# Mixture stage of a decoder kernel: blocks in pairs, six row buffers, six weight places

**Profiler page.** How to read it: one execution, slowest core, us unless ns; L and a number is a source line. 1 busy time by engine, 2 the same in 40 slices (tenths; PEclk the granted TensorE clock), 3 DMA queues, 4 the chain that set the end, 5 groups by cost and what they waited for, 6 DMA issues and landing times. The chain is left out here.

```text
span 2292.5 us, 40418 instructions
## 1 busy us (share of the span) xinstructions
PE 2129.5 (93%) x14879; PEld 1542.9 (67%) x14879; DVE 1309.8 (57%) x2393; ACT 926.9 (40%) x1673; POOL 990.1 (43%) x858
## 2 busy tenths in 40 slices
PE   7989999788999998889999999788989999989999
PEld 7658877577888887643333333276767777758888
DVE  4753677647787878553333333587862666653333
ACT  2432322345454544236666666225543332232221
POOL 2524565456666655216666665354533101002221
PEclk9999999899999999999999999998999999989999
DMA  3011100221111110376666766530021001001110
GB/s 131 35 60 46 38 33 7 73 65 60 56 56 60 56 56 28 117 285 174 130 161 143 199 144 141 121 95 36 2 79 46 28 15 56 1 28 56 55 55 32
DMA packets 55246, 175.50 MB, mean 77 GB/s; under 512 B 8100, under 2 KB 8356, under 8 KB 49700
## 3 DMA queue, kind: packets, MB, share of 16 engines
q1 hardware_dynamic: 34996, 128.56, 16.3%
q0 software_dynamic: 17280, 38.94, 9.2%
q10 hardware_dynamic: 2784, 5.51, 0.7%
HBM read 158.69 MB, written 33.16 MB: 84 GB/s over the span
## 5 line engine op out<-in xcount | busy, mean ns | idle before, releaser
L2447 PE MATMUL bank<-m_ring,m_bT 128*64 x576 | 262.6, 598 | 0.9 <-issue 0.7
L2449 PE MATMUL bank<-m_upper,m_bT 128*64 128x512 f32 x576 | 262.6, 598 | 0.0
L2370 DVE SCALAR_TENSOR_TENSOR m_prod<-bank,m_slot_rows,m_silu 64x256 f32<-64x256 f32 x144 | 69.6, 483 | 263.3 <-ACT m_silu L2121 260.7
L2447 PEld LDWEIGHTS bank<-m_ring,m_bT 128*64 128x64 f32 x576 | 72.9, 136 | 136.4 <-issue 136.4
L2093 POOL DMA_INDIRECT m_sum<-m_yb,m_idx x72 | 102.8, 1428 | 129.6 <-DVE m_yb L2381 120.8
L1083 ACT ACTIVATE y_att_p_rows<-bank,y_att_n_top 112x375 f32<-112x375 f32 x128 | 71.6, 572 | 181.4 <-DVE y_att_n_top L1129 181.4
L2173 ACT ACTIVATE m_upper<-m_ring 128x1024 f32 x144 | 143.4, 1047 | 2.2 <-issue 2.0
L2475 PE MATMUL bank<-m_ring,m_aT 128*64 x288 | 135.4, 592 | 0.7 <-DVE m_aT L2387 0.7
L2477 PE MATMUL bank<-m_upper,m_aT 128*64 128x512 f32 x288 | 135.4, 592 | 0.0
L333 PE MATMUL bank<-f_lead_hi,f_w_hi 128*128 128x448 f32 x288 | 111.6, 388 | 13.6 <-POOL f_w_lo L1601 4.2
L2179 ACT ACTIVATE m_upper<-m_ring 128x1024 f32 x72 | 76.1, 1057 | 99.7 <-PE bank L2477 99.7
(11 more groups left out here) (484 smaller groups left out, 6228.8 us busy)
## 6 DMA issues: line engine op xcount, KB each, us to landing
m_ring<-in_m_w SPq DMA_DIRECT2D x32, 1536.0 KB
f_lead_raw<-in_f_wq SPq DMA_DIRECT2D x64, 256.0 KB, 2.6
z_raw<-in_z_w SPq DMA_DIRECT2D x7, 1536.0 KB, 6.5
f_att_wo_raw<-in_f_wo SPq DMA_DIRECT2D x16, 512.0 KB, 4.4
m_sum<-m_slot_rows SPq DMA_DIRECT2D x4, 2048.0 KB, 17.2
x_c_raw<-in_ctxT SPq DMA_DIRECT2D x8, 752.0 KB, 10.3
y_c_raw<-in_ctxT SPq DMA_DIRECT2D x8, 752.0 KB, 9.9
a_raw<-in_a_wqk SPq DMA_DIRECT2D x8, 256.0 KB, 2.8
```

The lines of the kernel that those rows point to most:

```text
L2447: pe.matmul(ps_gu[u % 2][0:HP, :], bT[:, n % 2, k, 0:HP], ring[:, bass.ds(slot + at, D)], start=(k == 0), stop=(k == KC - 1))
L2449: o = pe.matmul(ps_gu[u % 2][HP:P, :], bT[:, n % 2, k, HP:P], upper[:, n % 2, at:at + D], start=(k == 0), stop=(k == KC - 1))
```

**Timings so far.**

| what | value |
|---|---|
| time, median of 3 runs (lowest, highest) | 2292.34 us (2287.67, 2297.75) |
| the profiled execution's own time | 2294.26 us |
| its span | 2292.5 us |
| PE busy in the span | 2129.5 us (93%) |
| mixture, first block's first matmul | at 1021.3 us |
| mixture, last scatter's issue | at 1470.5 us |
| granted clock of PE, 1050 to 1450 us | 1.00 |
| PE busy from 1050 to 1450 us | 398.5 of 400 us |
| mean busy share of the DMA engines, 1050 to 1450 us | 0.53 to 0.74 in the eight stretches of 50 us |

**Reference program.**

```python
E, TOPK, I = 32, 8, 256
router_scores = sigmoid(t @ Wr)                       # t: 896 x 512
_, idx = top_k(router_scores + expert_bias, TOPK)
w = take_along_axis(router_scores, idx); w = w / sum(w)
wfull = zeros((T, E)).at[arange(T)[:, None], idx].set(w)
g = einsum('th,ehi->tei', t, Wg)
u = einsum('th,ehi->tei', t, Wu)
act = silu(g) * u
moe = einsum('tei,te,eih->th', act, wfull, Wd)
shared = silu(t @ Wsg) * (t @ Wsu) @ Wsd
return resid + moe + shared
```

**Change tried.** Constants: `NR` 4 to 6, `RING` 5 to 6. PE takes two blocks together: gate and up of n and n+1, down of n-2 and n-1, rows of n+4 and n+5, products of n and n+1. Rows are gathered four ahead. GpSimd issues two gathers and then the scatters of two blocks. ACT copies the upper down weights of both blocks at the end of a pair; DVE copies both transposed products with one instruction. The shared unit `shared_up(FRONT)` goes ahead of the last two downs.

```diff
--- before.py
+++ after.py
@@ -38,9 +38,9 @@
 NBC = NBLK + NBLK % 2
 NHC = 2 * NBC
 RT = 3 * P
-NR = 4
+NR = 6
 TAIL = 10
-RING = 5
+RING = 6
 FRONT = 5
 SBUF_TOP = 229344
 NT = T // P
@@ -1965,6 +1965,7 @@
         upper_at = (nc.sbuf_base + 31) // 32 * 32
         one_row = sb("one_row", [P, 4, TOPK, P], F32R)
         one_blk = sb("one_blk", [P, 4, TOPK, NBC], F32R)
+        assert NBLK % 2 == 0
         assert 4 * TOPK * (P + NBC) >= 2 * EW
         upper = nc.alloc_sbuf_tensor_at(f"{name}_upper", [P, 2, EW], F32, offset=upper_at)
         spare = sb("spare", [P, NBC])
@@ -2011,7 +2012,7 @@
              "list", "idx"))
         (gu_done, silu_done, prod_done, at_done, aT_done, dn_done, add_done) = map(sem, (
             "gu", "silu", "prod", "at", "aT", "dn", "add"))
-        (bt_done, bT_done, yb_done, upper_done) = map(sem, ("bt", "bT", "yb", "upper"))
+        (bt_done, bT_done, yb_done, upper_gate, upper_down) = map(sem, ("bt", "bT", "yb", "upper_gate", "upper_down"))
         (tab_step, rank_mm, tab_mm, tabs_done, ob_done, row_done, first_sum, total_sum) = map(sem, (
             "tab_step", "rank_mm", "tab_mm", "tabs", "ob", "row", "first_sum", "total_sum"))
         block = ctx.enter_context(nc.Block())
@@ -2105,13 +2106,16 @@
             pool.wait_ge(tail_set, 16)
             pool.wait_ge(share_set, 16)
             pool.wait_ge(sums_set, 64)
-            for n in range(3):
+            for n in range(4):
                 gather(n)
-            for n in range(NBLK):
-                if n + 3 < NBLK:
-                    gather(n + 3)
+            for n in range(0, NBLK, 2):
+                for ahead in (n + 4, n + 5):
+                    if ahead < NBLK:
+                        gather(ahead)
                 if n:
+                    scatter(n - 2)
                     scatter(n - 1)
+            scatter(NBLK - 2)
             scatter(NBLK - 1)
 
         @block.scalar
@@ -2166,18 +2170,18 @@
                 act.wait_ge(ring_in, rank * 16 + 16)
                 return slot
 
-            def copy_upper_gate(n, slot):
+            def copy_upper_gate(n):
                 if n >= 2:
                     act.wait_ge(gu_done, FRONT + n - 1)
                 for i in range(2):
-                    act.activation(upper[:, n % 2, i * KC * EI:(i + 1) * KC * EI], ring[:, bass.ds(slot + i * KC * EI, KC * EI)],
-                                   ACT.Copy).then_inc(upper_done, 1)
-
-            def copy_upper_down(n, slot):
+                    act.activation(upper[:, n % 2, i * KC * EI:(i + 1) * KC * EI],
+                                   ring[:, bass.ds(slots[n] + i * KC * EI, KC * EI)], ACT.Copy).then_inc(upper_gate, 1)
+
+            def copy_upper_down(n):
                 if n >= 2:
                     act.wait_ge(dn_done, FRONT + n - 1)
-                act.activation(upper[:, n % 2, 2 * KC * EI:EW], ring[:, bass.ds(slot + 2 * KC * EI, NC * D)],
-                               ACT.Copy).then_inc(upper_done, 1)
+                act.activation(upper[:, n % 2, 2 * KC * EI:EW], ring[:, bass.ds(slots[n] + 2 * KC * EI, NC * D)],
+                               ACT.Copy).then_inc(upper_down, 1)
 
             def load_odd():
                 act.wait_ge(x_done, NT)
@@ -2188,24 +2192,22 @@
             collect_a(3)
             act.wait_ge(tabs_done, 4)
             act.wait_ge(list_done, NT)
-            slot = upper_slot(0)
-            copy_upper_gate(0, slot)
+            slots = {0: upper_slot(0)}
+            copy_upper_gate(0)
             collect_a(4)
-            copy_upper_down(0, slot)
-            slot = upper_slot(1)
-            copy_upper_gate(1, slot)
+            slots[1] = upper_slot(1)
+            copy_upper_gate(1)
             collect_rows(0)
             collect_rows(1)
-            copy_upper_down(1, slot)
-            for n in range(NBLK):
-                if 1 <= n < NBLK - 1:
-                    slot = upper_slot(n + 1)
-                    copy_upper_gate(n + 1, slot)
-                silu_of(FRONT + n)
-                if 1 <= n < NBLK - 1:
-                    copy_upper_down(n + 1, slot)
-                if n + 2 < NBLK:
-                    collect_rows(n + 2)
+            for n in range(0, NBLK, 2):
+                for now in (n, n + 1):
+                    silu_of(FRONT + now)
+                    if now + 2 < NBLK:
+                        slots[now + 2] = upper_slot(now + 2)
+                        copy_upper_gate(now + 2)
+                        collect_rows(now + 2)
+                copy_upper_down(n)
+                copy_upper_down(n + 1)
                 if n == NBLK - TAIL + 2:
                     load_odd()
             silu_of(unit_of(FRONT))
@@ -2380,12 +2382,11 @@
                     dve.wait_ge(summed[2 * at + 1], 16 * pairs_in(at, n - 1))
                 dve.tensor_copy(yb[:, n % 2, :], ps_d[(FRONT + n) % 2][:, :]).then_inc(yb_done, 1)
 
-            def collect_block(n):
+            def collect_pair(n):
                 u = FRONT + n
-                dve.wait_ge(at_done, u + 1)
-                dve.wait_ge(dn_done, u - 1)
-                dve.tensor_copy(aT[:, u % 2], ps_a[:, u % 2 * EI:(u % 2 + 1) * EI].rearrange("p (c s) -> p c s", c=NC)
-                                ).then_inc(aT_done, 1)
+                dve.wait_ge(at_done, u + 2)
+                dve.wait_ge(dn_done, u)
+                dve.tensor_copy(aT[:, :, :, :], ps_a[:, :].rearrange("p (u c s) -> p u c s", u=2, c=NC)).then_inc(aT_done, 2)
 
             def add_odd(b):
                 dve.wait_ge(odd_in, 32)
@@ -2396,13 +2397,15 @@
                 dve.wait_ge(odd_first, b + 1)
                 dve.tensor_tensor(x[:, b, :], x[:, b, :], x2[:, b, :], ALU.add).then_inc(odd_done, 1)
 
-            for n in range(NBLK):
+            for n in range(0, NBLK, 2):
                 prod_block(n)
+                prod_block(n + 1)
                 if n:
+                    collect_y(n - 2)
                     collect_y(n - 1)
-                collect_block(n)
-                if n >= NBLK - 3:
-                    for b in range(3 * (n - NBLK + 3), min(3 * (n - NBLK + 3) + 3, NT)):
+                collect_pair(n)
+                if n >= NBLK - 4:
+                    for b in range(3) if n == NBLK - 4 else range(3, NT):
                         add_odd(b)
             def add_first(b):
                 dve.wait_ge(add_done, b + 1)
@@ -2416,6 +2419,7 @@
                 dve.wait_ge(total_sum, b + 1)
                 dve.bn_stats(g.stats[:, b, :], x[:, b, :])
 
+            collect_y(NBLK - 2)
             collect_y(NBLK - 1)
             prod_shared(5)
             prod_shared(6)
@@ -2441,7 +2445,7 @@
             def gate_up_halves(n, slot):
                 u = FRONT + n
                 pe.wait_ge(prod_done, u - 1)
-                pe.wait_ge(upper_done, 3 * n + 2)
+                pe.wait_ge(upper_gate, 2 * n + 2)
                 for k in range(KC):
                     at = 2 * EI * k
                     pe.matmul(ps_gu[u % 2][0:HP, :], bT[:, n % 2, k, 0:HP], ring[:, bass.ds(slot + at, D)],
@@ -2469,7 +2473,7 @@
             def down_halves(n, slot):
                 u = FRONT + n
                 down_waits(u)
-                pe.wait_ge(upper_done, 3 * n + 3)
+                pe.wait_ge(upper_down, n + 1)
                 for c in range(NC):
                     at = 2 * KC * EI + c * D
                     pe.matmul(ps_d[u % 2][0:HP, :], aT[:, u % 2, c, 0:HP], ring[:, bass.ds(slot + at, D)],
@@ -2567,27 +2571,33 @@
 
             pe.wait_ge(tabs_done, 4)
             pe.wait_ge(etab_done, 1)
-            turn_rows(0)
-            turn_rows(1)
+            for n in range(4):
+                turn_rows(n)
+
             def slot_of(n):
                 rank = pe.value_load(rtab[0:1, 2 * n:2 * n + 1], min_val=0, max_val=E_MOE - 1)
                 return pe.snap(rank % RING * EW), pe.snap(rank * 16 + 16)
 
-            slot, loaded = slot_of(0)
-            for n in range(NBLK):
-                pe.wait_ge(ring_in, loaded)
-                pe.wait_ge(bT_done, n + 1)
-                gate_up_halves(n, slot)
-                if n + 1 < NBLK:
-                    slot_next, loaded = slot_of(n + 1)
+            slots = {0: slot_of(0), 1: slot_of(1)}
+            for n in range(0, NBLK, 2):
+                for now in (n, n + 1):
+                    slot, loaded = slots[now]
+                    pe.wait_ge(ring_in, loaded)
+                    pe.wait_ge(bT_done, now + 1)
+                    gate_up_halves(now, slot)
+                    if now + 2 < NBLK:
+                        slots[now + 2] = slot_of(now + 2)
                 if n:
-                    down_halves(n - 1, slot_before)
-                if n + 2 < NBLK:
-                    turn_rows(n + 2)
+                    down_halves(n - 2, slots[n - 2][0])
+                    down_halves(n - 1, slots[n - 1][0])
+                for ahead in (n + 4, n + 5):
+                    if ahead < NBLK:
+                        turn_rows(ahead)
```

(5 more changed lines are left out.)

**After the run.** Change in run time: +0.47%.

Both kernels ran ten times side by side. The kernel before took 2295.25 us (median; 2287.67 to 2299.98), the changed one 2303.34 us (2299.24 to 2312.83). The ratio is 1.0047, with a 95% interval from 1.0031 to 1.0062: slower by about 0.5%.

A forecast was written before the change was run, and what follows sets the result against it. It took the mixture as bound by PE, without idle time at full clock, 6.1 us a block. 7 us saved, about 5.5 us paid at the ends and 2 us or so in gather waits gave 2292 us, range 2275 to 2309.

The forecast's parts named there:

- nearly nothing: Whole kernel: 7 us saved, about 5.5 us paid at the ends, 2 us or so more in gather waits.
- no change: Whole kernel: the case that the time stays within 0.5% of the kernel before, chance 0.52.
- At the head ... an estimated 2.5 us more.: Stage start: PE turns four blocks, then waits uncovered for ACT to collect the fourth and later rows, 2.5 us more.
- 7 us saved.: Steady pairs: one of two changes between matmuls and transposes goes, 0.2 us a pair, 7 us for 36 pairs.
- The early and late waits of PE for a product also go.: Mixture of blocks: PE's early and late waits for a product, about 1 us each, disappear.
- 2 us or so more in gather waits.: Pairs: four scatters precede two gathers, so waits persist or grow by a few us, most where odd sums are loaded.
- Even so PE waits 8.2 us in 8 places: Kernel before: gathers issued some 7.5 us before use still leave PE waiting 8.2 us in 8 places.
- The end moves by some 3 us.: Tail: shared unit precedes the last downs, results come 1.7 us apart, last scatter awaits the one before; some 3 us.
- The sixth weight place buys little, as PE shows no wait for the ring: Weight loads: a sixth place buys little because PE shows no wait for the ring; no size given.

**Why the prediction failed in its direction.**

The forecast was 2292 us, "nearly nothing". Measured were 2303.3 us against 2295.3 us: slower by 0.47% (0.31 to 0.62%), outside "no change" by the interval though within the range of 2275 to 2309 us. The main cause is that gathered rows came too late for the new order, at two kinds of places. At the start of the stage PE waits for rows of four blocks before its first matmul and then runs at half clock: block 4 starts 11.8 us late. Further on, at blocks 8 and 66, it waits for rows that are gathered behind four scatters: 9.4 us lost. The gain of the pairs, 9.7 us up to block 66, pays for less than half of the two. With only two blocks' rows ahead of the first block the kernel took 2296.9 us, with gathers six blocks ahead, before the scatters, 2294.7 us, and with both 2288.9 us (the kernel before beside it: 2293.0).

- "At the head ... an estimated 2.5 us more." This is the step that failed most: 11.8 us against 2.5. It counted only the wait for ACT's collection (measured at 2.8 us), and took the third and fourth block's rows to be there. They landed 7 and 9 us after their issue, while weights were loading; PE waited 2.6 and 2.0 us for them. Behind these waits the granted clock fell, a cost that the forecast put at nothing: 21.0 us at half clock in the stage's first 60 us, against 4.0 us before, with matmuls 0.85 us apart instead of 0.43. With the rows of blocks 2 and 3 transposed only behind block 0's and block 1's matmuls, as before, PE did not wait for them, and block 4 started 10.3 us earlier. How long gathers take there differs between executions: with the same first six gathers, the profile of the version that gathers six blocks ahead had block 4 5.5 us earlier.
- "7 us saved." The mechanism was right and the size too small: 0.30 us for each pair (12.21 to 11.91 us), not 0.2. The forecast took 0.13 us for each transpose "by their 0.66 us", which for four would be 0.165 us; a record's length is not the distance between starts, though. By the starts, transposes follow each other at 0.11 us in the short groups and in the long ones, so twelve of them need 1.31 of the 1.46 us, six need 0.65 of the 0.81 us, and 0.15 us go to the change each time, to which come 0.10 us before it and 0.05 us at the second matmul behind it. Between blocks 10 and 66 the gain is 9.1 us. In a version with the waits mended, one added change of that kind in each pair raised 11.91 to 12.21 us again and cost 8.6 us.
- "The early and late waits of PE for a product also go." They do: 3.2 us in 3 places before, none in the changed kernel's mixture. They lie in the start and the tail, where other waits outweigh them.
- "2 us or so more in gather waits." This term failed too, at about 10 us: the pair at block 8 took 4.2 us and the one at block 66 5.9 us longer than 11.9. The reason given was right (four scatters stand ahead of two gathers, 5.7 us are left), and so was the place where it expected most, at the load of the odd sums (block 66). The general case was even better than feared, since a gather lands in 3.8 us as a rule (median); the two exceptions were priced too low, and behind each the clock fell again. Gathers issued six blocks ahead, before the scatters, took both away: 2294.7 us with that alone.
- "Even so PE waits 8.2 us in 8 places" for gathered rows. A misreading: the row that it cites was of weight loads, which wait some 0.8 us before each group of transposes in any case. PE itself lost 1.5 us.
- "The end moves by some 3 us." About right. From block 68 to the end of the stage the loss grows by 3.6 us. It lies in the chain of the last scatters, each held back by the one before: taking the last blocks singly ended the stage 2.9 to 5.9 us earlier. Moving the shared unit back changed nothing, but it did not bring the last downs forward either. The whole kernel did not gain from single blocks in time, with 2284.0 us against 2283.3 with pairs to the end; in the profiles untouched parts made up for the 5.9 us: 2.6 us less behind the stage and 3.0 us less ahead of the mixture.
- "The sixth weight place buys little, as PE shows no wait for the ring" of weight places. Wrong for pairs: with five the changed kernel took 2319.2 us, because ACT waited up to 9.0 us for weights whose place was freed later, and PE 8.0 us behind it. The reason given held for the order of before.

The sum by the trace: 11.8 us lost up to block 4, 0.6 gained, 3.9 lost at block 8, 9.1 gained, 5.5 lost at block 66, 3.6 lost in the tail, which is 15.1 us in the stage; 5.1 us come back behind it. That last part is not explained by the change. The next stage took 222.1 us instead of 226.3 and the one after it 278.1 instead of 280.7, each with 6.8 us less at half clock, although no edit touches them (the stretch ahead of the two took 1.8 us more); over the profiles of fourteen kernels the former ranged from 222.1 to 229.6 us, with 13.7 to 23.9 us of it at half clock.

The forecast's idea was therefore sound in the pairs and wrong at their edges. With rows of only two blocks ahead of the first, gathers ahead of the scatters, rows collected before weights are copied, and the last blocks singly (which by itself showed no gain in time), the kernel took 2281.8 and 2284.0 us in two trials: ratios of 0.9949 and 0.9948 to the kernel before (0.9929 to 0.9966).

**What to carry to other kernels.**

A deeper pipeline is paid at its start: list what must have arrived before the first step of the new order, and price it by what those transfers take in the traffic of that moment (7 to 9 us here, not the 3.8 us of the steady state), plus the half clock behind such waits (17 us more of it here). Put transfers that are wanted soon ahead of stores in a shared queue as soon as their buffer is free; here that needed no further buffer. And the gain of grouping is the number of changes removed times the cost of one, read from starts and not from busy times.

**What the runs showed of the hardware.**

- A change from matmuls to transposes and back costs PE 0.30 us, with both operands at hand: 0.10 before the transposes, 0.06 at the second of them, 0.09 behind the last, 0.05 at the second matmul. Fp32 transposes of 128x128 start 0.11 us apart, in groups of six as of twelve.
- An indirect gather of 128 rows of 2176 bytes landed in 3.4 us at best, 3.8 us as a rule, and up to 9.0 us while weights of 1.5 MB were loading; a scatter of 64 rows of 2 KB with addition took 3.4 to 9.7 us. The Trainium skill, "DMA: Bandwidth & Descriptors", section "Queues, rings and completion order", says that each DMA engine takes turns between the queues that have work for it; the traces agree in so far as gathers in their own queue slow down when another queue loads: the six slowest (6.1 to 9.0 us) had 0.31 to 1.12 MB of other queues in the 4 us behind their issue, the 41 with at most 0.01 MB took 3.4 to 4.4 us. It is not the whole of it, since the first gather had 0.86 MB beside it and landed in 4.3 us.
- Two waits of 2.6 and 2.0 us at the stage's start, and one of 3.2 us at block 8, were each followed by matmuls at 1.2 GHz; the single wait of 1.5 us in the kernel before was not.
- Stages that no edit touches differ by up to 7.5 us from profile to profile. A gain of a few us in one stage can vanish there, so the timed ratio decides.
